# A tower of table lookups and gated pair layers on one core: its 1024-wide products done by seven half-size products in place of eight

## The chip, the cores and the metric

The kernel runs on one core of a Trainium2 chip. Its time is the device time of one execution in microseconds (us). Five engines work side by side, each through its own instructions in order: TensorE (PE, the matrix products), VectorE (DVE), ScalarE (ACT), GpSimd (POOL) and SyncE (SP, which issues DMAs). They meet only at semaphores.

## What is computed

The reference looks up 8 rows of 1024 numbers for each of 2048 samples, one from each of 8 tables. It puts the rows of fields 2 and 3 through two layers (relu, then tanh), and each of the pairs (0,1), (2,3) and (4,5) through a hidden layer of 2048 x 1024 with relu and a second layer. The results are summed with fields 6 and 7, divided by 5, and go through a small top network.

```python
x_not = jnp.take(field_vectors, not_idx, axis=1)                  # fields 2, 3
t = jnp.tanh(jax.nn.relu(x_not @ Wn1 + bn1) @ Wn2 + bn2)
iv = field_vectors.at[:, not_idx, :].set(t)
v = jnp.concatenate([iv[:, pairs[:, 0]], iv[:, pairs[:, 1]]], axis=-1)
pair = jax.nn.relu(v @ W1 + b1) @ W2 + b2                         # and_pairs, or_pairs
h = jnp.concatenate([z, dense_ctx], axis=1)                       # z: the sum, divided
h = jnp.maximum(h @ W_top1 + b_top1, 0.0)
h = jnp.maximum(h @ W_top2 + b_top2, 0.0)
y = h @ W_top3
```

## The kernel before

The kernel multiplies the tables, not the samples: tables 0 to 5 have 1250 rows (table 1: 1000), fewer than 2048 samples. Everything is float32; each operand is split into a part hi, rounded to the format that TensorE multiplies, and the rest lo = x - hi, and each product is made of three matmuls (`three_passes`, lines 809 to 811): hi with hi, hi with lo, lo with hi. A matmul here has a stationary operand of 128 rows by up to 128 columns, loaded first (LDWEIGHTS, PEld), and a moving operand that streams up to 512 columns past it.

The program has four stretches, written as a list of segments (lines 224 to 235):

1. The NOT layers ("columns"): tables 2 and 3, transposed, times Wn1, and the result times Wn2. Units of two pieces of 250 table rows (500 moving columns); the weights are stationary in blocks of 128 x 128. A unit has 8 output blocks, each the sum over 8 blocks of the inner size (kb): 8 x 8 x 3 = 192 matmuls. Each layer has 5 units. ACT evacuates a block with its bias and relu or tanh (line 480) and stores it to DRAM.
2. The half tables ("rows"): each of tables 4, 5, 0, 2 (now after tanh), 3 and 1 times its half of the hidden weights, so that a pair's hidden layer is the sum of two looked-up rows. A piece of 250 table rows is two stationary tiles of 125 rows; the weights move, 512 columns at a time, in two sides: 2 x 2 x 8 x 3 = 96 matmuls a piece, 29 pieces. ACT evacuates (line 486); where the table carries the pair's bias (4, 0 and 2), DVE adds it (line 645).
3. The fold: the second pair layers times W_top1 / 5, in 16 groups of 24 matmuls, 128 stationary columns by 512 moving ones.
4. The top: in 4 chunks of 512 samples, POOL gathers rows by DMA, DVE adds them, PE turns them (line 893) and multiplies them with the folded weights.

In stretches 1 and 2 a layer's weights lie in SBUF as a whole (`w_hi`, `w_lo`); the next layer's blocks overwrite them one by one while the last unit runs: ACT makes hi (line 503), DVE lo (line 333). The pieces go through two buffers: DVE makes x_hi (line 635) and x_lo (line 637). Four PSUM banks take the products in turn.

## Time and profile before

| | |
|---|---|
| median of 3 runs | 1554.71 us (1547.64 to 1557.87) |
| the profiled execution, first to last instruction | 1559.9 us |
| PE busy | 1526.6 us, 98% |
| DVE, ACT, POOL busy | 467.4, 273.0, 174.2 us |
| DMA | 206.09 MB, mean 132 GB/s |

The profile gives no time for that execution besides its span; the span is 5.2 us above the median of the runs. Busy PE time counts a matmul up to its modelled end, which overlaps the next matmul: what a matmul costs is read from the distance of the starts. Engine names are as above; PEld is the loading of stationary operands. "Idle" in a row is the time that the engine waited just before, with what released it.

### The profile page before, as it was taken

How to read it: one execution, taken by the hardware profiler on the slowest of the kernel's cores; microseconds unless marked ns; L12 is line 12 of the kernel's file. 1: busy time of each engine (PE TensorE's matmuls, PEld its weight loads, DVE VectorE, ACT ScalarE, POOL GpSimd, SP SyncE). 2: the span in 40 equal slices, each digit the busy share in tenths (PEclk: the TensorE clock that was granted, in tenths of full speed). 3: DMA queues.
4: the chain of work that ended last, by engine and by line, in shares of the span. 5: the costliest groups of instructions: out<-in, count | busy, mean ns of one | idle time of the engine just before them, and what ended most of it. 6: DMA issues, size and time to landing. Idle time of an engine off the chain costs nothing.

```text
span 1559.9 us, 16328 instructions
## 1 busy us (share of the span) xinstructions
PE 1526.6 (98%) x6764; PEld 1229.7 (79%) x6764; DVE 467.4 (30%) x443; ACT 273.0 (17%) x405; POOL 174.2 (11%) x146
## 2 busy tenths in 40 slices
PE   6999999999999999999999999999999899999998
PEld 5888888888887777777777777777887777787775
DVE  4311122111122231142222331101345544435350
ACT  3111131111221131131111221111112221222121
POOL 0000000000000000000000023200004434435330
PEclk9999999999999999999999999999999999999999
DMA  7422144222243253263222352423216656647440
GB/s 286 159 100 77 69 136 169 104 101 98 76 176 99 72 199 107 73 220 99 99 99 72 109 210 98 131 96 100 94 70 212 202 185 192 203 147 245 137 161 2
DMA packets 72666, 206.09 MB, mean 132 GB/s; under 512 B 6536, under 2 KB 27144, under 8 KB 71584
## 3 DMA queue, kind: packets, MB, share of 16 engines
q1 hardware_dynamic: 16760, 86.86, 16.0%
q0 software_dynamic: 18432, 67.12, 13.5%
q10 hardware_dynamic: 37416, 51.32, 10.0%
q8 instruction: 39, 0.64, 0.2%
q14 instruction: 19, 0.16, 0.0%
HBM read 155.09 MB, written 50.18 MB: 132 GB/s over the span
## 4 chain that ended last, share of the span: by engine, by line
PE 94%; DMA 2%; DVE 2%; POOL 1%; issue 1%; ACT 0%; SPq 0%; POOLq 0%; ACTq 0%; DVEq 0%
PE bank L809 30%; PE bank L811 30%; PE bank L810 30%; PE bank L893 3%; DMA stage<-half,ids_now 2%; PE bank L928 1%; POOL stage L423 1%; DVE stage L748 1%; PE bank L938 0%; DMA stage<-x_pieces_in 0%; DMA stage<-w_blocks_in 0%; DVE stage L757 0%; PE bank L867 0%; PE bank L909 0%; DVE x_lo L771 0%
## 5 line engine op out<-in xcount | busy, mean ns | idle before, releaser
L809 PE MATMUL bank<-x_hi,w_hi 128*128 128x500 f32 (+2 forms) x904 | 356.3, 394 | 13.1 <-DVE w_lo L333 13.1
L809 PE MATMUL bank<-w_hi,x_hi 128*125 128x512 f32 x928 | 365.6, 394 | 0.3 <-DVE w_lo L333 0.3
L810 PE MATMUL bank<-w_lo,x_hi 128*125 128x512 f32 x928 | 365.2, 394 | 0.0
L811 PE MATMUL bank<-w_hi,x_lo 128*125 128x512 f32 x928 | 365.1, 393 | 0.0
L811 PE MATMUL bank<-x_hi,w_lo 128*128 128x500 f32 (+2 forms) x904 | 352.9, 390 | 0.0
L810 PE MATMUL bank<-x_lo,w_hi 128*128 128x500 f32 (+2 forms) x904 | 352.7, 390 | 0.0
L635 DVE CAST x_hi<-stage 128x2000 fp32r<-128x2000 f32 (+1 forms) x57 | 69.3, 1217 | 501.0 <-PE bank L811 482.2
L809 PEld LDWEIGHTS bank<-x_hi,w_hi 128*128 128x128 f32 x904 | 172.6, 191 | 47.3 <-issue 13.6
L809 PEld LDWEIGHTS bank<-w_hi,x_hi 128*125 128x125 f32 x928 | 171.7, 185 | 44.4 <-issue 0.7
L811 PEld LDWEIGHTS bank<-w_hi,x_lo 128*125 128x125 f32 x928 | 171.7, 185 | 43.9
L810 PEld LDWEIGHTS bank<-w_lo,x_hi 128*125 128x125 f32 x928 | 172.2, 186 | 42.9
L811 PEld LDWEIGHTS bank<-x_hi,w_lo 128*128 128x128 f32 x904 | 172.0, 190 | 35.0
L810 PEld LDWEIGHTS bank<-x_lo,w_hi 128*128 128x128 f32 x904 | 172.4, 191 | 34.3 <-issue 0.5
L486 ACT ACTIVATE small<-bank 125x512 f32<-125x512 f32 x116 | 69.2, 597 | 521.7 <-PE bank L811 516.0
L637 DVE TENSOR_TENSOR x_lo<-stage,x_hi 128x2000 fp32r<-128x2000 f32 (+1 forms) x57 | 128.2, 2250 | 2.0
L423 POOL DMA_INDIRECT stage<-half,ids_now x96 | 110.0, 1146 | 159.4 <-PE bank L893 137.1
L480 ACT ACTIVATE small<-bank,columns 128x500 f32<-128x500 f32 x80 | 54.2, 678 | 347.6 <-PE bank L811 347.2
L406 POOL TENSOR_SCALAR stage<-stage 128x1024 f32<-128x1024 f32 x4 | 12.0, 3006 | 899.0 <-DMA stage<-w_blocks_in 899.0
L645 DVE TENSOR_TENSOR small<-small,stage 125x512 f32<-125x512 f32 x60 | 41.5, 692 | 214.9 <-ACT small L486 214.9
L748 DVE TENSOR_TENSOR stage<-stage 128x1024 f32<-128x1024 f32 x64 | 76.8, 1221 | 64.7 <-DMA stage<-half,ids_now 51.0
L333 DVE TENSOR_TENSOR w_lo<-stage,w_hi 128x1024 fp32r<-128x1024 f32 x48 | 57.6, 1222 | 104.1 <-ACT w_hi L503 104.0
L557 ACT ACTIVATE x_hi<-bank 128x512 fp32r<-128x512 f32 x96 | 52.0, 593 | 93.4 <-PE bank L893 93.4
(63 smaller groups left out, 864.5 us busy)
## 6 DMA issues: line engine op xcount, KB each, us to landing
stage<-x_pieces_in SPq DMA_DIRECT2D x29, 1000.0 KB, 5.5
half<-small ACTq DMA_DIRECT2D x116, 250.0 KB
stage<-w_blocks_in SPq DMA_DIRECT2D x52, 512.0 KB, 4.3
hidden_t<-small ACTq DMA_DIRECT2D x40, 250.0 KB
stage<-hidden_t SPq DMA_DIRECT2D x10, 1000.0 KB, 5.2
tanh_t<-small ACTq DMA_DIRECT2D x40, 250.0 KB
stage<-tanh_t SPq DMA_DIRECT2D x10, 1000.0 KB, 4.8
stage<-fold_pieces_in SPq DMA_DIRECT2D x8, 1024.0 KB, 4.8
```

What stands on the lines that cost most here:

```text
L333: engine.tensor_tensor(lo, raw, hi, ALU.subtract).then_inc(w_split, 1)
L423: pool.indirect_dma_start(out=looked[:, slot, j, :], out_offset=None, in_=src, in_offset=bass.IndirectOffsetOnAxis(ap=index.bitcast(U32), ...
L480: act.activation(out_ring[:, ring, 0:2 * COLS], bank[ring][:, 0:2 * COLS], func, bias=columns[:, col + j:col + j + 1]).then_inc(bank_free, 1)
L486: act.activation(src, bank[ring][0:s.tile, :], ACT.Copy).then_inc(bank_free, 1)
L557: act.activation(x_hi[:, cb, 4 * h:4 * h + 4, tile * P:(tile + 1) * P], bank[4 + h][:].rearrange("p (b c) -> p b c", b=4), func).then_inc( ...
L635: dve.tensor_copy(x_hi[:, buffer, :, cols], x_raw(q % 2, s.cols)).then_inc(x_rounded, 1)
L637: dve.tensor_tensor(x_lo[:, buffer, :, cols], x_raw(q % 2, s.cols), x_hi[:, buffer, :, cols], ALU.subtract).then_inc(x_split, 1)
L748: op = dve.tensor_tensor(a, a, b, ALU.add)
L809: pe.matmul(out, s_hi, m_hi, start=start, stop=False)
L810: pe.matmul(out, s_hi, m_lo, start=False, stop=False)
L811: return pe.matmul(out, s_lo, m_hi, start=False, stop=stop)
L893: last = pe.transpose(bank[4 + h][:, b * P:(b + 1) * P], looked[:, slot, 0, kb * P:(kb + 1) * P], identity[:])
```

## The change

Stretches 1 and 2 are written again; fold and top keep their matmuls. A product of two matrices, each cut into 2 x 2 quarters, takes eight products of quarters; one level of Strassen's scheme (in Winograd's form) takes seven, of quarters or of sums of quarters. `PRODUCTS` lists them: the s are sums of the table's quarters, the t of the weights'. The results go into two sets of PSUM banks, A and B, and products 2, 4, 5 and 6 add to what their bank holds; between them the running sums are copied to an SBUF buffer `acc`, and the four result quarters C11, C12, C21, C22 appear after products 1, 5, 6 and 4.

The work is a list of jobs, each a row of slots, one product a slot. A NOT layer has ten pieces: one "left" job (4 slots of two blocks, as before: 192 matmuls) and two "cols" jobs of four pieces (7 slots of 4 tiles of 12 matmuls: 336). A half-table job ("rows") takes two pieces (7 slots of 2 tiles: 168 matmuls) or, where a table has five, one piece by itself, a single (7 slots of 1 tile: 84). In order they are: table 4: pair, single, pair; table 5: pair, single, pair; tables 0 and 2: five pairs; tables 3 and 1: pair, single, three pairs. The bias now goes with tables 5, 3 and 1 (`j.bias`). The stationary tile of a half table is 128 wide: the three columns past 125 are set to zero once.

The operands of slot n are made after the sums of slot n - 3 (RING = 3 buffers). ACT makes every hi, of x also (DVE did that), DVE every lo, the sums of x and those of the NOT weights; POOL sums the half-table weights. At each slot ACT and DVE first do `sums_out`, which waits for that slot's products, and then the operands. The NOT weights are read from DRAM by every job anew, not once a layer. Stores are issued by SP, not by ACT. The loops are written out.

Three places show the order of the instructions.

DVE, at the program's start, before the first matmul (x is a table piece, w a weight block, two blocks in the changed kernel); before, then now:

```order
L614 UNCONDITIONAL_BRANCH
L635 CAST x_hi<-stage 128x8x250 [waits x_landed0]
L637 TENSOR_TENSOR x_lo<-stage,x_hi 128x8x250 [waits x_rounded]
L333 TENSOR_TENSOR w_lo<-stage,w_hi 128x8x128 [waits w_rounded]
L635 CAST x_hi<-stage 128x8x250 [waits x_landed1]
L637 TENSOR_TENSOR x_lo<-stage,x_hi 128x8x250 [waits x_rounded]
```

```order
L1018 TENSOR_TENSOR w_ring0_102<-w_raw_50,w_ring0_102 128x2048 [waits w_rounded]
L1018 TENSOR_TENSOR w_ring1_103<-w_raw_50,w_ring1_103 128x2048 [waits w_rounded]
L1018 TENSOR_TENSOR w_ring2_104<-w_raw_50,w_ring2_104 128x2048 [waits w_rounded]
L990 TENSOR_TENSOR x_ring0_105<-x_raw_49,x_ring0_105 128x2000 [waits x_rounded]
L990 TENSOR_TENSOR x_ring1_106<-x_raw_49,x_ring1_106 128x2000 [waits x_rounded]
L1126 SCALAR_TENSOR_TENSOR b2<-columns 128x8 [waits consts_landed]
```

The first table operand stood ahead of the first weights; now it stands behind three loads of weights, and ACT has the same order.

DVE, in a half table that carries a bias: before, one piece and its four bias sums; now, slots 4 to 6 of a pair that a pair follows (`xq` and `xr` are the next job's table quarters and operands):

```order
L635 CAST x_hi<-stage 128x8x250 [waits x_landed0,products]
L637 TENSOR_TENSOR x_lo<-stage,x_hi 128x8x250 [waits x_rounded]
L645 TENSOR_TENSOR small<-small,stage 125x512 [waits bank_free] x4
L635 CAST x_hi<-stage 128x8x250 [waits x_landed1,products]
L637 TENSOR_TENSOR x_lo<-stage,x_hi 128x8x250 [waits x_rounded]
L645 TENSOR_TENSOR small<-small,stage 125x512 [waits bank_free] x4
```

```order
L1092 TENSOR_TENSOR acc_108<-bank5,acc_108 125x512 [waits u3_made]
L990 TENSOR_TENSOR xr_110<-xq_111,xr_110 128x8x125 [waits x_rounded]
L1095 TENSOR_TENSOR acc_108<-bank4,acc_108 125x512 [waits u2_taken,tile_done]
L1095 TENSOR_TENSOR acc_108<-bank5,acc_108 125x512 [waits u2_taken,tile_done]
L990 TENSOR_TENSOR xr_110<-xq_111,xr_110 128x8x125 [waits x_rounded]
L993 TENSOR_TENSOR xq_111<-xq_111 128x1000 [waits x_split,x_landed3]
L993 TENSOR_TENSOR xq_111<-xq_111 128x1000 [waits x_summed,x_landed2]
L993 TENSOR_TENSOR xq_111<-xq_111 128x1000 [waits x_summed]
L1098 TENSOR_TENSOR acc_108<-bank0,bias_row_113 125x512 [waits stored6,tile_done]
L1098 TENSOR_TENSOR acc_108<-bank1,bias_row_113 125x512 [waits stored7,tile_done]
```

Line 1098 empties the banks that the next job's first products take, and it stands behind an operand and three sums of the next job.

ACT, around the weights of the fold, z (W_top1): before, between the evacuations of table 3; now, in the last job, behind its slot 0:

```order
L486 ACTIVATE small<-bank3 125x512 [waits stored3,products]
L493 DMA half_3<-small 125x512 [waits bank_free]
L503 ACTIVATE z_hi<-stage 128x8x128 [waits w_scaled]
L486 ACTIVATE small<-bank0 125x512 [waits stored0,products]
L493 DMA half_3<-small 125x512 [waits bank_free]
```

```order
L804 ACTIVATE xr_110<-xq_111 128x8x125 [waits tile_done,x_summed] x2
L912 ACTIVATE z_hi_114<-z_raw_128 128x1024 [waits tile_done,z_scaled]
L912 ACTIVATE z_hi_114<-z_raw_128 128x1024 [waits z_scaled] x3
L804 ACTIVATE xr_110<-xq_111 128x8x125 [waits tile_done,x_summed] x2
L804 ACTIVATE xr_110<-xq_111 128x8x125 [waits tile_done,x_landed4]
L894 ACTIVATE fold_x0_116<-fold_raw0_126 128x2048 [waits tile_done,fold_landed0]
```

The four conversions of z now stand together, ahead of the table operands of slots 4 to 6.

The core of the diff (class `Plan` lays out buffers and counts; `place_of` names a place in `acc`; `HOME` the place of a product's weights; `at` the slot, counted from a table's first, behind which half r of product k's weights is made):

```diff
+PRODUCTS = [("x11", "w11", "A"), ("x12", "w21", "B"), ("s2", "t2", "A"), ("s1", "t1", "B"),
+            ("s3", "t3", "A"), ("s4", "w22", "B"), ("x22", "t4", "A")]
...
+        for j in jobs:
+            j.x0 = len(self.x_items)
+            if j is jobs[0] or (j.kind == "rows" and j.before.kind != "rows"):
+                free_after = [-1] * RING
+            for k in range(2 if j.kind == "left" else SLOTS):
+                n, final_slot = (j.n0, j.n0 + 3) if j.kind == "left" else (j.n0 + k, j.n0 + k)
+                ring = len(self.x_items) % RING
+                if j.kind == "rows":
+                    at = n - RING
+                else:
+                    at = max(n - RING, free_after[ring])
+                free_after[ring] = final_slot
+                self.x_at.setdefault(at, []).append((j, k, len(self.x_items)))
+                self.x_items.append((j, k))
...
+            if first.before.kind != "rows":
+                at = {(0, 0): -3, (0, 1): -3, (0, 2): -2, (0, 3): -2, (0, 4): -2, (0, 5): -1, (0, 6): -1,
+                      (1, 0): -1, (1, 1): -1, (1, 2): -1, (1, 3): 0, (1, 4): 1, (1, 5): 2, (1, 6): 3}
+            else:
+                at = {(0, k): k - SLOTS for k in range(SLOTS)} | {(1, 0): -2, (1, 1): -2, (1, 2): -1, (1, 3): 0,
+                                                                 (1, 4): 1, (1, 5): 2, (1, 6): 3}
...
+        jobs = [a_left, *a_steps, b_left, *b_steps]
+        for w, f, bias in ((2, 4, False), (3, 5, True)):
+            jobs += [rows_step(w, (f, 0), (f, 1), bias), rows_step(w, (f, 2), None, bias), rows_step(w, (f, 3), (f, 4), bias)]
+        jobs += [rows_step(4, (0, 0), (0, 1)), rows_step(4, (0, 2), (0, 3)), rows_step(4, (0, 4), (2, 0)),
+                 rows_step(4, (2, 1), (2, 2)), rows_step(4, (2, 3), (2, 4))]
+        jobs += [rows_step(5, (3, 0), (3, 1), True), rows_step(5, (3, 2), None, True), rows_step(5, (3, 3), (3, 4), True),
+                 rows_step(5, (1, 0), (1, 1), True), rows_step(5, (1, 2), (1, 3), True)]
...
+                def sums_of(c):
...
+                    pool.tensor_tensor(raw("t1"), raw("w12"), raw("w11"), ALU.subtract).then_inc(wq_summed, 1)
+                    pool.wait_ge(wq_summed, n + 1)
+                    pool.tensor_tensor(raw("w12"), raw("w22"), raw("w12"), ALU.subtract).then_inc(wq_summed, 1)
+                    pool.wait_ge(w_split, c["count"][0])
+                    pool.tensor_tensor(raw("w11"), raw("w22"), raw("t1"), ALU.subtract).then_inc(wq_summed, 1)
+                    pool.wait_ge(wq_summed, n + 3)
+                    pool.wait_ge(w_split, c["count"][1])
+                    pool.tensor_tensor(raw("w21"), raw("w21"), raw("w11"), ALU.subtract).then_inc(wq_summed, 1)
...
+                def operands_hi(n):
+                    for what, of, k, count in plan.w_at.get(n, ()):
+                        (w_hi_wide if what == "wide" else w_hi_round)(of, k, count)
+                    for j, k, i in plan.x_at.get(n, ()):
+                        x_hi_of(j, k, i)
...
+                for n, (j, k) in enumerate(slots):
+                    sums_out(n, j, k)
+                    operands_hi(n)
+                    if n == LAST:
+                        for i in range(4):
+                            act.wait_ge(z_scaled, i + 1)
+                            if i == 0:
+                                act.wait_ge(tile_done, done[LAST][-1])
+                            act.activation(z_hi[:, 2 * i:2 * i + 2, :], z_raw[:, i], ACT.Copy).then_inc(z_rounded, 1)
...
+                def x_sums_after(j, k):
...
+                    if k == 1:
+                        dve.wait_ge(x_landed[j.x_buf["x21"]], 16 * j.x_load["x21"])
+                        if j.x_free["s3"] is not None:
+                            dve.wait_ge(x_split, j.x_free["s3"][0])
+                        x_sum(q("s3"), q("x11"), q("x21"), ALU.subtract)
+                        dve.wait_ge(x_landed[j.x_buf["x22"]], 16 * j.x_load["x22"])
+                        dve.wait_ge(x_summed, j.sums0 + 1)
+                        x_sum(q("x21"), q("x21"), q("x22"), ALU.add)
+                        dve.wait_ge(x_summed, j.sums0 + 2)
+                        x_sum(q("x11"), q("x21"), q("x11"), ALU.subtract)
+                    elif k == 2:
+                        dve.wait_ge(x_summed, j.sums0 + 3)
+                        dve.wait_ge(x_split, j.x0 + 2)
+                        x_sum(q("x12"), q("x12"), q("x11"), ALU.subtract)
...
+                def sums_out(n, j, k):
...
+                    for tile in range(j.group):
+                        at_tile = j.tiles0 + tile + 1
...
+                        elif k == 4 and j.bias:
+                            free("c22", tile)
+                            dve.tensor_tensor(place("c22", tile), sums_a(tile), bias(1), ALU.add).then_inc(u3_made, 1)
+                        if k == 4:
+                            dve.wait_ge(u3_made, at_tile)
+                            dve.tensor_tensor(place("c22", tile), sums_b(tile), place("c22", tile), ALU.add).then_inc(c22_done, 1)
+                        elif k == 5:
+                            dve.wait_ge(u2_taken, at_tile)
+                            dve.tensor_tensor(place("c12", tile), sums_b(tile), place("u2", tile), ALU.add).then_inc(c12_done, 1)
+                        elif k == 6 and j.bias:
+                            free("c21", tile)
+                            dve.tensor_tensor(place("c21", tile), sums_a(tile), bias(0), ALU.add).then_inc(c21_taken, 1)
...
+                    if n == plan.wide - RING:
+                        dve.wait_ge(x_split, plan.wide_x)
+                        pads = xr[:].rearrange("p r s k (a c) -> p (r s k a) c", a=2)[:, :, TILE:P]
+                        dve.memset(pads.bitcast(F32), 0.0).then_inc(pads_cleared, 1)
+                    operands_lo(n)
...
+                def step_slot(n, j, k):
...
+                    for tile in range(j.group):
+                        b = tile if which == "A" else 4 + tile
+                        count = j.tiles0 + tile + 1
+                        if k < 2:
+                            bank_before(j, tile, b)
+                        elif k == 2:
+                            pe.wait_ge(s1_taken, count)
+                        elif k == 3:
+                            pe.wait_ge(c11_done, count)
+                        elif k == 4:
+                            pe.wait_ge(u2_taken, count)
+                        else:
+                            pe.wait_ge(c22_done, count)
+                        if tile == 0:
+                            pe.wait_ge(x_split, i + 1)
+                            if j.kind == "cols":
+                                pe.wait_ge(w_split, n + 1)
+                            elif j.before.weights != j.weights:
+                                pe.wait_ge(w_split, j.w_count[k])
+                        for kb in range(HALF):
+                            start, stop = k in (0, 1, 3) and kb == 0, kb == HALF - 1
...
-                                side, tile = (j // 2, j % 2) if s.kind == "rows" else (0, j)
-                                rows = slice(tile * s.tile, (tile + 1) * s.tile)
-                                cols = slice(side * WIDE, (side + 1) * WIDE)
-                                out = bank[g % 4][0:s.tile, :]
-                                stationary = x_hi[:, buffer, kb, rows], x_lo[:, buffer, kb, rows]
-                                moving = (w_hi[:, kb, cols], w_lo[:, kb, cols]) if s.kind == "rows" else (z_hi[:, kb, :], z_lo[:, kb, :])
-                            last = three_passes(out, stationary, moving, kb == 0, kb == KB - 1)
-                        last.then_inc(products, 1)
...
+                                cols = slice(tile * P, (tile + 1) * P)
+                                stationary = xr[:, i % RING, 0, kb, cols], xr[:, i % RING, 1, kb, cols]
+                                moving = w7[:, HOME[k], 0, kb, :], w7[:, HOME[k], 1, kb, :]
+                                out = bank[b][:]
+                            last = three_passes(out, stationary, moving, start, stop, partial=True)
+                        last.then_inc(tile_done, 1)
```

## Rows read from the trace of the kernel before

**Rows 1.** The page's part 1: busy us (share) x instructions of each engine.

```profile
PE 1526.6 (98%) x6764; PEld 1229.7 (79%) x6764; DVE 467.4 (30%) x443; ACT 273.0 (17%) x405; POOL 174.2 (11%) x146
```

**Rows 2.** All waits of PE: line, releaser: us in total, times, longest.

```profile
PE bank L893 <- DVE x_lo L771: 13.8, 6, 3.9
PE bank L809 <- DVE w_lo L333: 13.4, 2, 13.1
```

**Rows 3.** Timeline of PE: start us, us, tiles and shapes, first matmuls of stretches.

```profile
21.24 0.39 PE L809 MATMUL bank<-x_hi,w_hi 128*128 128x500 f32 x1
...
451.01 0.40 PE L809 MATMUL bank<-w_hi,x_hi 128*125 128x512 f32 x1
...
1097.66 0.40 PE L809 MATMUL bank<-z_hi,x_hi 128*128 128x512 f32 x1
...
1175.88 0.39 PE L809 MATMUL bank<-z_hi,x_hi 128*128 128x512 f32 x1
```

**Rows 4.** The page's part 5, weight loads: xcount, busy us, mean ns.

```profile
L809 PEld LDWEIGHTS bank<-x_hi,w_hi 128*128 128x128 f32 x904 | 172.6, 191 | 47.3 <-issue 13.6
L809 PEld LDWEIGHTS bank<-w_hi,x_hi 128*125 128x125 f32 x928 | 171.7, 185 | 44.4 <-issue 0.7
```

**Rows 5.** Timeline of the start: start us, us, engine, operation.

```profile
2.15 0.43 SPq L123 DMA_DIRECT2D stage<-x_pieces_in  x1
...
8.40 1.20 DVE L635 CAST x_hi<-stage 128x2000 fp32r<-128x2000 f32 x1 [2.06 <-DMA stage<-x_pieces_in]
...
9.63 2.24 DVE L637 TENSOR_TENSOR x_lo<-stage,x_hi 128x2000 fp32r<-128x2000 f32 x1
10.29 1.06 ACT L503 ACTIVATE w_hi<-stage 128x1024 fp32r<-128x1024 f32 x1
...
14.82 1.06 ACT L503 ACTIVATE w_hi<-stage 128x1024 fp32r<-128x1024 f32 x1 [0.36 <-DMA stage<-w_blocks_in]
```

**Rows 6.** Groups by line and form: xcount, busy us, mean ns, idle before.

```profile
L637 DVE TENSOR_TENSOR x_lo<-stage,x_hi 128x2000 fp32r<-128x2000 f32 x49 | 109.9, 2243 | 1.7
L333 DVE TENSOR_TENSOR w_lo<-stage,w_hi 128x1024 fp32r<-128x1024 f32 x48 | 57.6, 1222 | 104.1 <-ACT w_hi L503 104.0
L645 DVE TENSOR_TENSOR small<-small,stage 125x512 f32<-125x512 f32 x60 | 41.5, 692 | 214.9 <-ACT small L486 214.9
L486 ACT ACTIVATE small<-bank 125x512 f32<-125x512 f32 x116 | 69.2, 597 | 521.7 <-PE bank L811 516.0 <-DVE small L645 5.7
L480 ACT ACTIVATE small<-bank,columns 128x500 f32<-128x500 f32 x80 | 54.2, 678 | 347.6 <-PE bank L811 347.2 <-ACT small L480 0.5
L503 ACT ACTIVATE w_hi<-stage 128x1024 fp32r<-128x1024 f32 x48 | 49.7, 1057 | 40.9 <-DMA stage<-w_blocks_in 28.5 <-ACT small L480 7.3 <-DVE small L645 4.3
L333 POOL TENSOR_TENSOR z_lo<-stage,z_hi 128x1024 fp32r<-128x1024 f32 x4 | 14.6, 3654 | 58.4 <-ACT z_hi L503 58.4
L406 POOL TENSOR_SCALAR stage<-stage 128x1024 f32<-128x1024 f32 x4 | 12.0, 3006 | 899.0 <-DMA stage<-w_blocks_in 899.0
```

**Rows 7.** DMA issues: line, xcount, KB each, median us to landing.

```profile
stage<-x_pieces_in SPq DMA_DIRECT2D x29, 1000.0 KB, 5.5
stage<-w_blocks_in SPq DMA_DIRECT2D x52, 512.0 KB, 4.3
```

**Rows 8.** Windows: us, busy (x) of PE PEld DVE ACT POOL, PEclk, DMA share, GB/s.

```profile
449.00:1098.00 649.00, 648.70 (x2796) 517.47 (x2795) 170.49 (x145) 98.38 (x146) 30.94 (x13) 1.00 0.36 119
...
1170.00:1200.00 30.00, 27.55 (x141) 21.18 (x140) 17.84 (x24) 7.10 (x13) 14.66 (x13) 1.00 0.70 224
...
1238.00:1244.00 6.00, 5.46 (x17) 4.72 (x18) 5.14 (x7) 2.03 (x3) 2.36 (x2) 0.50 0.19 46
```

**Rows 9.** Timeline of PE, two matmuls that waited: [idle before <-releaser].

```profile
1181.54 1.16 PE L893 MATMUL bank<-identity,stage 128*128 128x128 f32 x8 [1.23 <-DVE x_lo L771]
...
1238.54 1.94 PE L893 MATMUL bank<-identity,stage 128*128 128x128 f32 x8 [3.93 <-DVE x_lo L771]
```

More of the change, by code:

```diff
@@ new lines, in table_path, with place_of @@
+        plan = Plan(jobs)
+        slots, done = plan.slots, plan.done
+        LAST = jobs[-1].n0
+        STEP_TILES = jobs[-1].tiles0 + jobs[-1].group
+        X_ALL, SUMS_ALL = len(plan.x_items), jobs[-1].sums0 + 4
+        phase_of_x = {i: at for at, items in plan.x_at.items() for _, _, i in items}
+        phase_of_w = {item[-1]: at for at, items in plan.w_at.items() for item in items}
+        def place_of(j, what, tile):
+            if j.kind == "cols":
+                return {"s1": 0, "c11": 0, "c22": 0, "u2": 4, "c12": 4, "c21": 4}[what] + tile
+            return {"s1": 0, "c11": 0, "u2": 2, "c12": 2, "c22": 4, "c21": 6}[what] + tile
@@ new lines, in table_path @@
+        STORES_OF = {1: "c11", 4: "c22", 5: "c12", 6: "c21"}
+        stores_before, stores = {}, [0] * 8
+        for j in jobs:
+            if j.kind == "left":
+                for m in range(8):
+                    stores_before[id(j), "left", m] = stores[m]
+                    stores[m] += 1
+            else:
+                for k, what in enumerate(("s1", "c11", "u2", None, "c22", "c12", "c21")):
+                    for tile in range(j.group if what else 0):
+                        stores_before[id(j), what, tile] = stores[place_of(j, what, tile)]
+                        if k in STORES_OF:
+                            stores[place_of(j, what, tile)] += 1
+            j.stores_after = list(stores)
@@ new lines, in _ @@
+                for c in plan.rounds:
+                    for name in ("w11", "w12", "w22", "w21"):
+                        free = c["free"][name]
+                        n = plan.wide - 1 - RING if free is None else phase_of_w[free[0]]
+                        w_loads.setdefault(n, []).append((load_round, c, name))
+                sp.sem_inc(y_free, 1)
+                sp.dma_start(bias_row[:], t["bo1"].partition_broadcast(P)).then_inc(bias_landed, 16)
+                first_and = next(j for j in jobs if j.weights == 5)
@@ L862, in bias_product @@
+                for u in range(FOLDS - 1):
+                    for i in range(2):
+                        fold(u, i)
                 def bias_product():
```

991 lines of the change are left out of this document (645 added, 346 removed).

## The prediction

> **What bounds the kernel now.** Read the engines' shares first: PE is busy 1526.6 of 1559.9 us [rows 1]. A busy share alone proves little, since busy spans overlap, so the waits come next: PE waited for another engine eight times, 13.1 us once before its first matmul and 13.8 us in the top, and in the 1098 us of NOT layers and half tables almost never (649.0 us of half tables hold 648.7 busy) [rows 2, 8]. So matmuls set the time there, and the third view prices one by the distance of starts. NOT layers: from 21.24 to 451.01 us stand 79 groups of 24, 1896 matmuls of 500 columns: 226.7 ns each. Half tables: from 451.01 to 1097.66 stand 29 x 96 = 2784 of 512 columns past 125 stationary ones: 232.3 ns. The fold has the same 512 columns past 128 stationary ones: 345 of them from 1097.66 to 1175.88, 226.7 ns [rows 3]. DVE works only 170.5 of the 649 us of half tables and ACT 98.4 [rows 8]: there is room beside PE, but it is room on average; what counts after the change is when each piece is ready.
>
> **Matmuls removed.** A NOT layer has 192 + 2 x 336 = 864 matmuls in place of 960; both layers save 192 x 0.2267 = 43.5 us. The half tables have 29 x 84 = 2436 in place of 2784: at the old price 348 x 0.2323 = 80.8 us less. Their stationary tile becomes 128 wide with 512 moving columns, the fold's form, so I take the fold's 226.7 ns: 2436 x 5.6 ns = 13.6 us more. Together 137.9 us. Here the rule in the Trainium skill, TensorE: Matmul & The Clock Gate, section on weight-path perf modes, can be weighed: fast weight load needs 128 stationary columns and an input that is not FP32. The trace shows the wider load taking 191 ns and the narrower 185 [rows 4], so no faster load, and yet the faster rhythm; by the rule, with these counted as FP32, the 13.6 us would be absent, and the rhythm bears them out.
>
> **The start.** Before, x landed at 8.40, DVE split it, one weight block followed and PE began at 13.1 [rows 2, 5]. Now ACT and DVE take three double blocks of weights ahead of the first x. Five loads of about 1 MB (5072 KB) precede. Before, 1000 KB had landed at 8.37 and 3536 KB at 14.82 (the conversion that waited for it): 393 KB a us, so the fifth lands near 18.7. Behind it stand on ACT the conversion of that block and of x, then DVE's x_lo. ACT takes 597 ns for 512 elements and 1057 for 1024 [rows 6], 0.90 ns each and 0.13 fixed: 1.98 us for 2048, 1.93 for 2000; DVE 2.24. PE begins at 18.7 + 6.15 + 0.25 of hand-overs = 25.1: **+12.0**.
>
> **Inside the NOT layers.** A slot of 48 matmuls lasts 10.9 us, a job of 7 76.2. DVE has in it 7 x (2.24 + 2.29) for lo, 4 x 2.24 and 4 x 2.29 for sums, 12 x 0.69 for results [rows 6]: 58.1 us. ACT about 46. Both fit, but unevenly: the operands of a job's products 0, 1, 2 are made during slots 4 to 6 of the job ahead and take DVE 9.1, 13.5 and 9.1 us. Followed through, product 2's operand is ready 4.5 us before its slot; the lead of two slots hides it. What shows is the job's end: after slot 4, c22 and its biases 2.3, w_hi 2.0, then DVE's 9.1, c12 adds and finishes 3.6, w_hi and x_hi 3.9 put ACT at about 21.5 us after slot 4, where the first C21 bank (0.68) should be empty at 21.8. Two such borders: 1.3 each, **+2.6**; if the queues slip, 4 at each of five borders, 20. Loads: 8 MB in and 4 MB out per job is 157 GB/s, against 224 moved in a stretch of the top [rows 8]; 1000 KB lands in 5.5 us [rows 7], asked for two slots ahead: hidden.
>
> **NOT layers to half tables.** The half-table weights can be asked for only when the last NOT weights are split. After the last slot ACT has four banks (0.7 beyond the slot) and three weight conversions, DVE a backlog of 2 us and three w_lo of 1.22 before the first product's second half is there: **+6**. POOL's sums (four of 3.65 a half, in series [rows 6]) end in time if the weights' 512 KB land at the old 4.3 us [rows 7]; they now come in 1 KB pieces, which the trace does not show; at half the rate it is 14, at best 4.
>
> **Inside the half tables.** A slot is 24 matmuls, 5.44 us, in a pair; 2.72 in a single. Two hand-overs lose their cover. (a) In a single, slot 5 adds to the bank of slot 3, which must have been added to C22: 0.60 or 0.69 take + 0.69 add + 0.2 = 1.5 to 1.6, with nothing between: three singles, 4.7. (b) Where the table has a bias, C21 is emptied by DVE, and the order shows an x_lo and three sums of the next job ahead of it. With 1000 elements at 1.20 us: 0.75 (C12) + 1.20 + 3.60 + 0.69 + 0.4 = 6.6 us after slot 5, whereas the next job is due after 5.44, or 2.72 behind a single. Pair to pair, twice: 1.2 each; single to pair, twice: 3.9 each; out of table 5 three w_lo more (3.66): 10.3 against 5.44, 4.8. Sum 15.0. The single of table 4, without bias: 0.8. Where ACT empties C21 nothing is added. Sum of the stretch: **+20.5**; from 8 (DVE and ACT meet well) to 41 (each twice as long).
>
> **The end of the half tables.** ACT's four conversions of z wait for POOL's scaling, 4 x 3.0 us after the load of 2 MB (about 11 us after the last job's start): near 24.5 us. Behind them stands the x of slot 4, due at 23.8 with the job's own delay of 2; after x_hi, x_lo and the u2 add it comes at 28: **+4**. The fold then waits for C21 of the last slot: **+1.6**. Each of these some 14 waits also drains the pipe, 0.39 - 0.227 = 0.17: **+2.4**.
>
> **The clock.** In the top PE waited 1.23 us at 1181.54 and the stretch kept 1.00; it waited 3.93 at 1238.54, and the six us from 1238 on were granted 0.50 [rows 8, 9], the 1.2 GHz level. Five of the new waits are 3.9 us or more. At the half rate six us lose 3; I take five us in all, from 0 to 15: **+5**. The Trainium skill, same page, section on why this matters, says too that gaps in PE's work bring the lower rate back; by it the sum would carry these five, with which the trace agrees.
>
> **The sum.** Costs 12.0 + 2.6 + 6 + 20.5 + 4 + 1.6 + 2.4 + 5 = 54.1; net 137.9 - 54.1 = 83.8. The profiled span of 1559.9 becomes 1476.1; the runs' median lies 5.2 below that execution, so **1471 us**.
>
> **Rivals.**
> (1) DVE becomes the bound: its three heavy slots of 31.7 us, with 5.5 of adds, exceed 32.6 of PE, and strided or waiting operations of only a tenth more use up the 4.5 us of lead. Then each of four NOT jobs loses about 5 and the half-table borders double: 1471 + 20 + 20 = about 1510. For it: the DVE share of 76% in these jobs and in-order queues. Against: DVE's rows spread little (2243 ns in 49 cases).
> (2) The borders hide: half-table, NOT and clock terms nearly vanish (20.5 to 8, 2.6 to 0, 5 to 0, 6 to 4): 1471 - 22 = 1449. For it: ACT has three quarters of the time free. Against: the order puts sums ahead of C21.
> (3) Padding buys nothing: 125 or 128 is not what makes the fold's rhythm faster, but where its operands lie. The 13.6 us go: 1485. For it: by the weight-load rule of the Trainium skill this is what would happen. For it in the rows: wider loads are no shorter. Against: 500 and 512 columns have one price at 128.
> (4) Slower than before: the lead of two slots is lost in the NOT layers, so that every slot ends with the chain w_hi, x_hi, x_lo (1.98 + 1.93 + 2.24 = 6.2 us) in the open. 36 slots x 6.2 = 223: about 1694. It decides from 83.8 / 36 = 2.3 us a slot. Against: two slots hold 21.8 us, the chain with all its sums 13.5.
>
> **How the numbers follow.** Chances: forecast 0.54, (1) 0.18, (2) 0.12, (3) 0.12, (4) 0.04. The likeliest is 1471. The bounds of the forecast's terms, not all at once, give 1449 to 1509; that holds (2), (3) and most of (1), so the range is 1448 to 1509 and leaves out (4) and half of (1). Within 1% of before, about what a measurement of this kernel can tell from no change, would be 1539 to 1570: no case ends there but a mild (4). Faster by over 1%: 0.94, same 0.02, slower 0.04.
>
> **What would show it.** Right: the half-table matmuls start 226.7 ns apart; PE's first matmul near 25 us; PE waits for DVE's C21 adds (line 1098) five times, for 1 to 5 us; one wait of about 6 at the first half-table job. Wrong: half-table rhythm at 232 ns (3); PE waiting for x_lo or w_lo inside NOT jobs (1); no wait at the biased borders (2); a span with PE idle above 100 us in the first 1000 (4).

## The result and the profile after

The kernel after takes 1513.68 us (median of four runs, 1512.01 to 1513.78), the kernel before beside it 1552.01 us (four runs, 1547.64 to 1557.87): ratio 0.9745, 95% interval 0.9713 to 0.9777. It is faster, by 38 us; 84 us were forecast, and the time lies above the range. The profiled execution has a span of 1510.0 us against 1476.1 forecast and 1559.9 before, so **33.9 us of the forecast gain are missing**, and they have to be found in places.

The engines' shares, part 1 of the page of the kernel after, answer to [rows 1]:

```profile
PE 1411.8 (93%) x6200; PEld 1141.9 (76%) x6200; DVE 825.8 (55%) x753; ACT 506.8 (34%) x593; POOL 270.4 (18%) x178
```

PE lost 115 us of work, but DVE gained 358 and POOL 96, and PE's share fell from 98 to 93%. Where PE stood still, the view of its waits tells (line, releaser: us in total, times, longest); it answers to [rows 2]:

```profile
...
PE bank L1234 <- DVE acc L1098: 21.9, 6, 10.6
PE bank L1234 <- DVE w L1046: 10.2, 3, 9.8
...
PE bank L1234 <- DVE acc L1080: 8.3, 2, 4.2
...
PE bank L1234 <- DVE acc L1086: 5.4, 1, 5.4
PE bank L1234 <- DVE acc L1092: 4.4, 3, 1.5
...
PE bank L1234 <- ACT acc L855: 0.7, 1, 0.7
```

Line 1098 is the biased C21, 1092 the C22 of a single, 1086 the u2 behind z, all three foreseen; line 1046 is w_lo at the first half-table job. Line 1080, the biased S1, was not. The starts of the stretches, from the timeline of PE (idle before in brackets), answer to [rows 3]:

```profile
25.48 0.76 PE L1234 MATMUL bank<-x_ring,w_ring 128*128 128x500 f32 x1 [25.48 <-DVE x_ring L990]
...
434.56 0.77 PE L1234 MATMUL bank<-w,xr 128*128 128x512 f32 x1 [9.85 <-DVE w L1046]
...
593.76 0.50 PE L1234 MATMUL bank<-w,xr 128*128 128x512 f32 x1 [1.51 <-DVE acc L1092]
...
603.48 0.50 PE L1234 MATMUL bank<-w,xr 128*128 128x512 f32 x1 [3.97 <-DVE acc L1098]
...
605.69 0.63 PE L1235 MATMUL bank<-w,xr 128*128 128x512 f32 x1
606.12 0.63 PE L1236 MATMUL bank<-w,xr 128*128 128x512 f32 x1
...
1046.07 0.47 PE L1234 MATMUL bank<-z_hi,fold_x 128*128 128x512 f32 x1 [0.88 <-DVE acc L1098]
```

From 434.56 to 1046.07 are 611.5 us. The 2436 matmuls at 226.7 ns are 552.2 of them; the waits in between (21.9, the 0.3 left of line 1046, 8.3, 5.4, 4.4, 0.7) are 41.0; there remain 18.3, of which some 14 drains of the pipe at the 0.17 of the prediction take 2.4. The clock takes 14.4: in seven stretches granted 0.50, each around a wait, 72 matmuls stand further than 226.7 ns from the next, 63 of them some 427 ns, as at 605.69, and their excess adds up to that. The last 1.5 us stay unassigned. Windows of the kernel after (columns as in [rows 8]: length, busy time of PE, PEld, DVE, ACT, POOL, granted clock, DMA share, GB/s):

```profile
592.50:599.00 6.50, 5.24 (x23) 4.33 (x24) 4.00 (x5) 1.95 (x2) 0.00 (x0) 1.00 0.17 52
604.60:608.00 3.40, 3.40 (x10) 2.63 (x9) 1.65 (x2) 0.00 (x0) 0.00 (x0) 0.50 0.40 88
645.60:659.20 13.60, 5.11 (x12) 4.09 (x13) 13.38 (x10) 2.10 (x2) 4.16 (x2) 0.50 0.20 56
```

Behind the wait of 1.51 us at 593.76 the clock stayed at 1.00; behind that of 3.97 at 603.48 it was 0.50, the 1.2 GHz level, for 3.4 us. Around the one of 10.6 that ended at 654.09 it was 0.50 for 13.6 us, but PE stood still for most of these and only its 12 matmuls behind the wait were slowed.

Why are the waits at a change of weights so long? The timeline of DVE, POOL and PE from table 5 to table 0 (start us, us, engine, operation):

```profile
635.35 3.20 POOL L718 TENSOR_TENSOR wq<-wq 128x1024 f32<-128x1024 f32 x1 [13.29 <-DVE w L1046]
...
638.07 0.69 DVE L1095 TENSOR_TENSOR acc<-bank,acc 125x512 f32<-125x512 f32 x1 [1.18 <-PE bank L1236]
...
638.62 2.41 POOL L720 TENSOR_TENSOR wq<-wq 128x1024 f32<-128x1024 f32 x1
639.22 5.16 DVE L1046 TENSOR_TENSOR w<-wq,w 128x1024 fp32r<-128x1024 f32 x3 [0.46 <-ACT w L829]
...
643.33 3.25 POOL L722 TENSOR_TENSOR wq<-wq 128x1024 f32<-128x1024 f32 x1 [2.30 <-DVE w L1046]
...
644.31 3.33 DVE L990 TENSOR_TENSOR xr<-xq,xr 128x1000 fp32r<-128x1000 f32 x1
...
646.66 3.17 POOL L725 TENSOR_TENSOR wq<-wq 128x1024 f32<-128x1024 f32 x1
647.57 5.87 DVE L993 TENSOR_TENSOR xq<-xq 128x1000 f32<-128x1000 f32 x3
653.35 1.28 DVE L1098 TENSOR_TENSOR acc<-bank,bias_row 125x512 f32<-125x512 f32 x2
...
654.09 0.80 PE L1234 MATMUL bank<-w,xr 128*128 128x512 f32 x1 [10.62 <-DVE acc L1098]
```

Read the two engines against each other. The x_lo that started at 644.31 takes 3.33 us in place of the prediction's 1.20, and it ends at 647.64, 1.06 us after POOL's sum did (643.33 + 3.25 = 646.58). The sum that started at 646.66 takes 3.17 in place of the 2.41 of the row at 638.62, which began before DVE's splits. They take turns, an operation at a time. The C12 add at 638.07, with one input in PSUM, keeps its 0.69 us beside a sum. Over the half tables it is the same: of the 194 splits and sums of 1000 or 1024 columns that DVE started between 400 and 1000 us, 18 took over 1.3 us, up to 3.4, and each of them ran beside a POOL sum. So DVE's x sums reach 653.35, and the last PE wait of this change is 10.6 us, not 4.8. This is a reading of rows; the first three experiments test it.

### The profile page after: what moved, and what is told of

It is laid out like the page before. It is cut to its first block, busy times and chain, and to the rows that moved or that the text cites. A ratio compares the mean times of both kernels' runs of the same rounds, so it can differ in the third digit from the quotient of the medians.

```text
span 1510.0 us, 15591 instructions
## 1 busy us (share of the span) xinstructions
PE 1411.8 (93%) x6200; PEld 1141.9 (76%) x6200; DVE 825.8 (55%) x753; ACT 506.8 (34%) x593; POOL 270.4 (18%) x178
## 4 chain that ended last, share of the span: by engine, by line
PE 74%; issue 12%; DVE 6%; DMA 4%; POOL 2%; ACT 1%; SPq 0%; POOLq 0%; DVEq 0%; ACTq 0%
PE bank L1236 23%; PE bank L1234 23%; PE bank L1235 23%; PE bank L1354 3%; DVE w L1046 2%; DMA looked<-half,ids_now 2%; PE bank L1389 1%; DVE xq L993 1%; DMA fold_raw<-fold_pieces_in 1%; DMA w_raw<-w_blocks_in 1%; POOL z_raw L732 1%; POOL looked L747 1%; DVE looked L1175 1%; DVE xr L990 1%; PE bank L1399 0%
## 5 line engine op out<-in xcount | busy, mean ns | idle before, releaser
L1234 PE MATMUL bank<-w,xr 128*128 128x512 f32 x812 | 323.4, 398 | 50.1 <-DVE acc L1098 21.1
L1235 PE MATMUL bank<-w,xr 128*128 128x512 f32 x812 | 321.4, 396 | 0.0
L1236 PE MATMUL bank<-w,xr 128*128 128x512 f32 x812 | 321.1, 395 | 0.0
L1234 PE MATMUL bank<-x_ring,w_ring 128*128 128x500 f32 x576 | 225.4, 391 | 25.5 <-DVE x_ring L990 25.5
L1236 PE MATMUL bank<-x_ring,w_ring 128*128 128x500 f32 x576 | 229.5, 398 | 0.0
L1235 PE MATMUL bank<-x_ring,w_ring 128*128 128x500 f32 x576 | 224.7, 390 | 0.0
L1234 PEld LDWEIGHTS bank<-w,xr 128*128 128x128 f32 x812 | 156.0, 192 | 88.8 <-DVE acc L1098 23.2
L804 ACT ACTIVATE xr<-xq 128x1000 fp32r<-128x1000 f32 (+1 forms) x112 | 108.1, 967 | 240.1 <-PE bank L1236 198.1
L990 DVE TENSOR_TENSOR xr<-xq,xr 128x1000 fp32r<-128x1000 f32 (+1 forms) x112 | 137.5, 1229 | 90.5 <-ACT xr L804 90.2
L1236 PEld LDWEIGHTS bank<-w,xr 128*128 128x128 f32 x812 | 155.6, 192 | 33.2
L1235 PEld LDWEIGHTS bank<-w,xr 128*128 128x128 f32 x812 | 155.9, 192 | 32.3
L1018 DVE TENSOR_TENSOR w_ring<-w_raw,w_ring 128x2048 fp32r<-128x2048 f32 x36 | 82.5, 2291 | 131.4 <-ACT w_ring L817 131.4
L747 POOL DMA_INDIRECT looked<-half,ids_now x96 | 108.8, 1134 | 233.1 <-PE bank L1354 207.0
L1234 PEld LDWEIGHTS bank<-x_ring,w_ring 128*128 128x128 f32 x576 | 108.7, 189 | 47.7 <-issue 25.4
L1235 PEld LDWEIGHTS bank<-x_ring,w_ring 128*128 128x128 f32 x576 | 109.6, 190 | 27.0
L1236 PEld LDWEIGHTS bank<-x_ring,w_ring 128*128 128x128 f32 x576 | 109.0, 189 | 22.4
L1175 DVE TENSOR_TENSOR looked<-looked 128x1024 f32<-128x1024 f32 x64 | 76.8, 1222 | 63.4 <-DMA looked<-half,ids_now 50.8
L1046 DVE TENSOR_TENSOR w<-wq,w 128x1024 fp32r<-128x1024 f32 x56 | 77.4, 1404 | 44.6 <-ACT w L829 44.6
L993 DVE TENSOR_TENSOR xq<-xq 128x1000 f32<-128x1000 f32 (+1 forms) x64 | 80.9, 1264 | 2.2
```

Source lines behind the costliest of these rows:

```text
L747: pool.indirect_dma_start(out=looked[:, slot, fields.index(f), :], out_offset=None, in_=src, in_offset=bass.IndirectOffsetOnAxis(ap=index. ...
L804: act.activation(x_operand(j, i, 0), x_source(j, k), ACT.Copy).then_inc(x_rounded, 1)
L990: dve.tensor_tensor(x_operand(j, i, 1), x_source(j, k), x_operand(j, i, 0), ALU.subtract).then_inc(x_split, 1)
L993: return dve.tensor_tensor(to, a, b, op).then_inc(x_summed, 1)
L1018: dve.tensor_tensor(ring[:, 1, :], w_wide_source(j, k), ring[:, 0, :], ALU.subtract).then_inc(w_split, 1)
L1046: dve.tensor_tensor(w_round_operand(c, k, 1), w_round_source(c, k), w_round_operand(c, k, 0), ALU.subtract).then_inc(w_split, 1)
```

## Experiments

Twelve runs follow, one of them the kernel after once more. Ratios are to the kernel before, which ran beside each of them: at 1558.8 us beside the tiny sums, C21 by ACT, rows of 512 and no padding, at 1552.6 to 1553.9 beside the others. Spans are set against the two profiled executions of the kernel after, 1510.0 and 1506.6. Its own two medians are 1513.68 and 1509.19, so a difference of some 5 us between runs taken at different times is read from the profiles and not from the times.

**POOL's sums made tiny.**

```
-                    raw = lambda name: wq[:, c["buf"][name], :]
+                    raw = lambda name: wq[:, c["buf"][name], 0:8]
...
+                    pool.memset(wq[:, c["buf"]["t1"], 8:], 0.0).then_inc(pool_cleared, 1)
...
```

> The kernel after, but POOL makes the sums of the half-table weights on 8 of 1024 columns only (the rest of the sums is left out; POOL clears the buffer of the first sum instead, which reads nothing from SBUF); every wait stays. Theory A, DVE and POOL hinder each other: DVE's w_lo and x_lo at the weight changes go from 1.4 to 5.2 us back to 1.20 to 1.22, the four long gaps of PE there (10.2, 4.5, 11.0, 4.6 us) fall to about 6, 0, 5, 0, the half-rate stretches behind them go too, and the run takes about 1490 us (1482 to 1500). Theory B, the gaps come from the length of the in-order queues of ACT and DVE alone, whatever POOL does: gaps as before, 1508 to 1514.

Measured: 1486.13 us, ratio 0.9544 (0.9507 to 0.9580), span 1481.1. Waits of PE, and the same place of the timeline as above:

```profile
PE bank L1236 <- DVE acc L1100: 16.0, 6, 4.7
...
PE bank L1236 <- DVE w L1048: 5.3, 1, 5.3
```

```profile
625.49 0.20 POOL L719 TENSOR_TENSOR wq<-wq 128x8 f32<-128x8 f32 x1
...
628.47 3.50 DVE L1048 TENSOR_TENSOR w<-wq,w 128x1024 fp32r<-128x1024 f32 x3 [0.46 <-ACT w L831]
...
630.91 1.11 POOL L723 TENSOR_TENSOR wq<-wq 128x8 f32<-128x8 f32 x1 [4.95 <-DVE w L1048]
631.88 1.21 DVE L992 TENSOR_TENSOR xr<-xq,xr 128x1000 fp32r<-128x1000 f32 x1
...
633.01 3.73 DVE L995 TENSOR_TENSOR xq<-xq 128x1000 f32<-128x1000 f32 x3
...
637.39 0.79 PE L1236 MATMUL bank<-w,xr 128*128 128x512 f32 x1 [4.67 <-DVE acc L1100]
```

Three splits take 3.50 us for 5.16, x_lo 1.21 for 3.33, three sums 3.73 for 5.87; the wait is 4.7 for 10.6, the one on w_lo 5.3 for 9.8, and the two at line 1080 (8.3 us) are gone from the list. Of 197 splits and sums between 400 and 1000 us only one takes over 1.3 us, by 0.03. (The 5.2 us in the expectation is three splits together.) That is theory A, and 25 to 29 us of span. But POOL is here also a quicker maker of what ACT waits for. Two runs part these.

**POOL reads as long, but is not waited for; POOL is as slow, but reads nothing.** Both start from the tiny sums.

```
 reading: behind each tiny sum, twice (512 columns; scratch lies on dense_w)
+                        pool.tensor_tensor(dense_w[:], scratch, scratch, ALU.subtract).then_inc(held, 1)
...
 slowness: ahead of each tiny sum, five times
+                        pool.memset(scratch, 0.0).then_inc(held, 1)
...
```

> As the run with sums on 8 columns, but behind each small sum POOL makes two useless sums of 512 columns on a buffer of its own in SBUF that nobody waits for (the rest of the weights' sums is left out). The results that ACT waits for come as early as there; POOL reads SBUF as long as in the kernel after. Theory A, POOL's reading holds up DVE's operations with two inputs in SBUF: DVE's x sums and splits at the weight changes grow to 2 us and more again, the long waits of PE come back (about 9, 4, 9, 4 us), 1500 to 1513 us. Theory C, POOL is merely a slow maker of what ACT waits for: nothing comes back, 1480 to 1490 us.

> As the run with sums on 8 columns, but ahead of each small sum POOL clears a buffer of its own five times, which reads nothing from SBUF (the rest of the weights' sums is left out): the results that ACT waits for come about as late as in the kernel after, and POOL reads almost nothing. Theory A: DVE stays at 1.20 us an operation, the waits stay short or grow by the delay alone, 1484 to 1496 us. Theory C: the long waits come back, 1503 to 1514 us.

Measured: 1500.18 us (ratio 0.9649, 0.9611 to 0.9687) with the reading, 1486.40 (0.9561, 0.9522 to 0.9599) with the slowness alone. From the run that reads, groups of POOL and DVE between 390 or 400 and 1000 us, and waits of PE:

```profile
L712 POOL TENSOR_TENSOR dense_w<-dense_w 96x512 fp32r<-96x512 f32 x64 | 84.0, 1313 | 2.5
...
L1059 DVE TENSOR_TENSOR w<-wq,w 128x1024 fp32r<-128x1024 f32 x56 | 78.2, 1417 | 45.3 <-ACT w L842 45.3
```

```profile
PE bank L1247 <- DVE acc L1111: 19.6, 6, 8.2
...
PE bank L1247 <- DVE w L1059: 7.1, 1, 7.1
...
PE bank L1247 <- DVE acc L1093: 5.9, 2, 2.9
```

From the run that only clears, the same groups:

```profile
L712 POOL MEMSET dense_w<- 96x512 f32 x160 | 83.7, 523 | 254.9 <-DVE w L1059 246.5
...
L1059 DVE TENSOR_TENSOR w<-wq,w 128x1024 fp32r<-128x1024 f32 x56 | 67.4, 1222 | 47.5 <-ACT w L842 47.4
```

POOL works 84 us on the added operations in both. Where it reads, w_lo takes 1417 ns again and waits of 7.1, 2.9, 8.2 and 2.9 us stand at the changes; where it writes only, w_lo keeps 1222 ns, every wait of PE between the start and the fold is that of the tiny sums within 0.1 us, and so is the time, within 0.3 us. Theory C falls. With the reading the waits came back by about half: a useless sum lasts 1.3 us, a real one 2.4 alone, and between two of them DVE gets its turn.

**DVE makes the sums itself.** POOL's four operations a half table move to DVE, each behind the w_lo that it waits for. The kernel after ran again beside it as a measure.

> The kernel after, unchanged, as the measure for the three beside it: 1510 to 1518 us.

> The kernel after, but DVE makes the sums of the half-table weights, right behind the splits that they wait for, in place of POOL. Theory A, the two engines hinder each other so much that DVE is free earlier if it does POOL's work itself: eight sums of 1.22 us a table, 9.8 us of DVE more over 16 slots, DVE's other work back at 1.2 us, gaps at the weight changes about 6, 0, 5, 0 us: 1490 us (1484 to 1500). Theory B, the sums are as much in the way on DVE as on POOL: 1505 us or more.

Measured: kernel after again 1509.19 us (0.9705, 0.9668 to 0.9742); with the sums on DVE 1500.21 (0.9652, 0.9611 to 0.9693). Waits of PE:

```profile
PE bank L1236 <- DVE acc L1100: 19.5, 6, 8.2
...
PE bank L1236 <- DVE w L1024: 6.1, 1, 6.1
PE bank L1236 <- DVE acc L1082: 5.9, 2, 2.9
```

Neither expectation: 9 us less, not 20. Without POOL an operation is 1.22 us again, but waits stay at the same changes of weights (6.1, 2.9, 8.2 us): the sums now stand in DVE's own queue there, ahead of the next job's work. Doing POOL's work is cheaper for DVE (1.22 a sum) than waiting for POOL to do it, and not free.

**ACT empties the biased C21.**

```
                         (ACT)
-                        elif k == 6 and j.kind == "rows" and not j.bias:
+                        elif k == 6 and j.kind == "rows":
                             take("c21", tile, c21_taken)
...
                         (DVE)
...
-                            dve.tensor_tensor(place("c21", tile), sums_a(tile), bias(0), ALU.add).then_inc(c21_taken, 1)
+                            dve.wait_ge(c21_taken, at_tile)
+                            dve.tensor_tensor(place("c21", tile), place("c21", tile), bias(0), ALU.add).then_inc(c21_biased, 1)
```

The expectation counts tables by their weights; its change from table 3 to 4 is the one from table 5 to table 0.

> The kernel after, but in the jobs with a bias ACT empties the bank of C21 and DVE adds the bias later in SBUF, so that PE no longer waits for DVE there. Theory A, the DVE queue (x_lo and three sums ahead of C21) makes the waits at the borders of biased jobs: the waits behind line 1098 (21.9 us in 6) go, of which some 10 belong to the change from table 3 to 4, where the new weights keep PE waiting about 5 to 8 us anyway; 12 to 16 us less with the half-rate stretches, about 1499 us. Theory B, the next job's own operands are as late as C21: PE waits for x_lo in its place and the time is 1508 to 1514.

Measured: 1494.48 us, ratio 0.9594 (0.9557 to 0.9632). Waits of PE:

```profile
PE bank L1242 <- DVE acc L1094: 7.2, 1, 7.2
...
PE bank L1242 <- DVE xr L998: 3.7, 1, 3.7
PE bank L1242 <- ACT acc L863: 2.8, 4, 0.8
```

The waits of 21.9 us behind the biased C21 are gone; for them PE waits 3.7 us once for x_lo of table 0's first job and 2.1 us more for ACT. Behind z the wait grew from 5.4 to 7.2, probably because PE comes there earlier now, which no run separates. Theory A; the time is 4.5 us below the expected 1499, no more than the two medians of the kernel after lie apart.

**Rows of 512 in the NOT layers.** The kernel before kept x in rows of 512 elements; the new ring has 500.

```
-        x_ring = [at(f"x_ring{i}", [P, 2, HALF, ROWS2], (RING + i) * SLOT, F32R) for i in range(RING)]
+        x_ring = [at(f"x_ring{i}", [P, 2, HALF, WIDE], (RING + i) * SLOT, F32R) for i in range(RING)]
... (0:ROWS2 of each row is used)
```

> The kernel after, with the x operands of the NOT layers laid out in rows of 512 elements, of which 500 are used, in place of rows of 500. Theory A, the layout of the moving rows makes the mean distance of the NOT layers' matmuls 229.4 instead of 226.7 ns: it falls to 226.7 and 1728 x 2.7 ns = 4.7 us go, 1509 us. Theory B, something else that runs beside them (transfers, or ACT and DVE writing) stretches some of them: the distance stays near 229.4 and the time at 1513 to 1515.

Measured: 1507.19 us, ratio 0.9678 (0.9641 to 0.9716). Windows inside the NOT layers, first of the kernel after, then of this run:

```profile
140.00:240.00 100.00, 100.00 (x437) 82.05 (x437) 61.73 (x40) 54.96 (x56) 0.00 (x0) 1.00 0.65 212
```

```profile
140.00:240.00 100.00, 100.00 (x443) 82.97 (x442) 62.37 (x40) 55.00 (x56) 0.00 (x0) 1.00 0.64 212
```

443 matmuls in 100 us in place of 437: 226 against 229 ns, with the same load of DVE, ACT and DMA. From PE's first matmul to its wait ahead of the half tables are 394.0 us (429.96 - 10.42 - 25.52) in place of 399.2 (434.56 - 9.85 - 25.48). Theory A, by the profile; why rows 2000 bytes apart slow some matmuls, no run here tells.

**The padding taken off, and the padding alone.** In the kernel after the stationary slices and banks go back to 125; in the kernel before they become 128 (each cut shows one line of two).

```
 the kernel after, without padding
-                                cols = slice(tile * P, (tile + 1) * P)
+                                cols = slice(tile * P, tile * P + TILE)
...
 the kernel before, with padding
-                                rows = slice(tile * s.tile, (tile + 1) * s.tile)
+                                rows = slice(tile * s.tile, tile * s.tile + P)
...
```

> The kernel after with the padding undone: the stationary tiles of the half tables have 125 columns again and the banks 125 rows. Theory A, the width alone sets the rhythm: 2436 matmuls 232.3 ns apart in place of 226.7, 13.6 us more, 1527 us. Theory B (rival 3), the rhythm comes from where the operands lie: 226.7 ns as now, 1513 us.

> The kernel before with the padding alone: the stationary tiles of its half tables are read 128 columns wide and fill 128 rows of the bank, of which 125 are used. Theory A, the width sets the rhythm whatever else the kernel does: 2784 matmuls 226.7 ns apart in place of 232.3, 15.6 us less than before, ratio 0.990. Theory B, the rhythm of 226.7 ns in the kernel after comes from its other tiles and banks: ratio 1.000.

Measured: 1521.87 us without padding (ratio to before 0.9776, 0.9738 to 0.9814); the kernel before with padding 1541.97 us, 0.9924 of itself (0.9893 to 0.9956): less than 2%, but clear of 1. A window of half tables, of the kernel after, of it without padding, and of the kernel before with padding:

```profile
700.00:740.00 40.00, 40.00 (x178) 33.14 (x177) 17.09 (x18) 13.34 (x17) 0.00 (x0) 1.00 0.36 115
```

```profile
700.00:740.00 40.00, 40.00 (x173) 31.75 (x172) 17.18 (x17) 12.49 (x16) 0.00 (x0) 1.00 0.33 105
```

```profile
700.00:740.00 40.00, 40.00 (x178) 33.13 (x177) 12.25 (x12) 4.80 (x8) 0.00 (x0) 1.00 0.29 97
```

178 matmuls against 173 in 40 us, whatever the kernel around them: the width sets the pace. Without the padding the half tables last 623.9 us in place of 611.5 and 613.7 (the two executions of the kernel after): 10 to 12 of the 13.6 us, in part because longer slots also shorten waits at their ends (the one on w_lo 9.2 us, not 9.8).

**x first at the start.** The first half of x is converted ahead of all weights, the second behind the first block.

```
+                elif j is jobs[0]:
+                    at = k - RING - 1
```

> The kernel after, but ACT and DVE convert the first half of x ahead of all weights and the second half right behind the first block of weights. Theory A, the order of the conversions alone makes the late start: the second load lands near 11 us, conversion and split of the weights take 2.0 + 2.2, PE begins near 15.5 in place of 25.5, and all ten microseconds stay won, about 1504 us. Theory B, the loads set the pace: PE begins early but then waits between its first slots for the blocks that land later, and less than 5 us are won, 1509 us or more.

Measured: 1502.18 us beside 1509.19 of the kernel after. Timeline of PE:

```profile
15.66 0.78 PE L1236 MATMUL bank<-x_ring,w_ring 128*128 128x500 f32 x1 [15.66 <-DVE w_ring L1020]
...
423.06 0.77 PE L1236 MATMUL bank<-w,xr 128*128 128x512 f32 x1 [9.08 <-DVE w L1048]
```

PE begins 9.8 us earlier, no wait follows in the NOT layers, and the first half-table matmul comes 10.2 us before the 433.29 of the execution beside it. Theory A in the profile; the times of the runs are 7.0 us apart, and the stretch from the fold to the end alone differs by 4 us between the two executions of the kernel after (463.9 and 459.6).

**All together.** x first, rows of 512, C21 by ACT, sums on DVE, and z converted with its scale in one pass of ACT with the second part on DVE; then the same with POOL making the sums again.

> The kernel after with five changes: x first at the start; rows of 512 elements for x of the NOT layers; C21 of jobs with a bias emptied by ACT, its bias added in SBUF; sums of the half-table weights on DVE; ACT converts z with the scale in the same pass and DVE makes its second part, so POOL does nothing for the products. Theory A, the causes are apart and their gains add up: 10 + 5 + 27 + 10 (of C21, what is left when POOL is out) + 5 for z, about 1457 us (1450 to 1470). Theory B, they hide each other, and one wait takes the other's place: 1475 us or more.

> The version with five changes, but with the sums of the half-table weights on POOL again (four changes). Theory A, DVE and POOL hinder each other here too: the gaps at the weight changes grow back by 3 to 4 us at the first and 1 us at the others, with 4 us of clock: 8 to 10 us more than the 1455 of all five, 1463 to 1467. Theory B, with C21 on ACT the delay of DVE is hidden: 1454 to 1458.

Measured: 1455.04 us (1453.95 to 1455.84), ratio to before 0.9358 (0.9324 to 0.9391), and 0.964 of the 1509.19 of the kernel after: it beats both, and it is 2 us below theory A's 1457. With POOL's sums 1466.81 (0.9443, 0.9402 to 0.9485), measured at another time: 11.8 more, inside theory A's 1463 to 1467, though 8 to 10 more were expected. PE's waits in the version with all five:

```profile
PE bank L1244 <- DVE w L1025: 6.3, 1, 6.3
PE bank L1244 <- DVE acc L1083: 5.9, 2, 2.9
PE bank L1244 <- DVE acc L1095: 4.4, 3, 1.5
PE bank L1244 <- ACT acc L834: 2.8, 4, 0.8
PE bank L1244 <- DVE xr L969: 2.5, 1, 2.5
```

Between the start and the fold PE now waits 21.9 us in all.

## Why the prediction was wrong

The 33.9 us, term by term, in us of span (the last column adds up to 34.0, with 0.1 of rounding; the NOT layers took 437.9 us before, 451.01 - 13.1, and 399.2 now):

| term of the sum | forecast | measured | missing |
|---|---|---|---|
| start, PE from 13.1 on | 12.0 | 12.4 | 0.4 |
| matmuls of the NOT layers, 226.7 ns | -43.5 | -38.7 | 4.8 |
| borders of the NOT jobs | 2.6 | no wait | -2.6 |
| NOT layers to half tables | 6 | 9.85 | 3.9 |
| first S1 of tables 5 and 3, line 1080 | 0 | 8.3 | 8.3 |
| C21 at the change from table 5 to 0 | 4.8 | 10.6 | 5.8 |
| z and slot 4 | 4 | 5.4 | 1.4 |
| clock, from the first half-table job on | 5 | 14.4 | 9.4 |
| singles, pair to pair, single to pair, fold, drain | 19.7 | 18.8 | -0.9 |
| rest of the half tables, unassigned but for 0.3 of line 1046 | 0 | 1.8 | 1.8 |
| from the fold to the end | as before, 462.2 | 463.9 | 1.7 |

- **Direction and gross gain: right.** The 137.9 us of matmuls came, but for the 4.8 of the NOT layers. The padding is worth what its rhythm said: 226.7 for 232.3 ns in both kernels, so rival 3 falls.
- **The failed step: "NOT layers to half tables" and "inside the half tables" took DVE's operations at their durations of before**, 1.20 and 1.22 us, and POOL's sums as a matter of their own latency alone (they "end in time if the weights' 512 KB land"). The queues were followed in the right order: with POOL reading next to nothing, the change out of table 5 waits 4.7 us against 4.8 forecast and the entry into the half tables 5.3 against 6. But the sums run just then, DVE's operations with two inputs in SBUF take up to 3.4 us beside them, and that made 3.9 + 8.3 + 5.8 = 18.0 us of waits that the sum did not have. It was told apart from POOL's slowness by the two runs with added operations. The Trainium skill, SBUF — State Buffer, section on who interferes with whom, states it: a DVE instruction with two SBUF inputs contends with a GpSimd instruction that reads SBUF, not with one that only writes it. The trace agrees with both halves (w_lo 1417 ns beside reading, 1222 beside clearing), and with the C adds from PSUM that keep 0.69. The prediction weighed other rules of the Trainium skill and not this one.
- **The clock: mechanism right, size wrong.** Five waits of 3.9 us and more were foreseen, and the prediction's own row had 3 us lost behind one such wait; five would be 15, of which the sum took 5 without giving a reason. Seven came (9.85, 4.1, 3.97, 10.6, 4.2, 3.96, 5.4) and lost 14.4 us, 1.4 to 2.5 each, just inside the bound of 15. In part it follows from the step above: when the sums became tiny, the waits up to the fold fell by some 19 us and the span by 25.5 against the nearer execution.
- **NOT layers: "226.7 ns each" was taken from operands in another layout.** With rows of 512 the stretch takes 394.0 us, and the forecast without its borders was 437.9 - 43.5 = 394.4. Rival 3 had this thought, that where operands lie sets the rhythm, for the wrong stretch.
- **Borders of the NOT jobs: too pessimistic**, 2.6 forecast, none seen.
- **Singles and ordinary biased borders: right**, 1.5 and 3.97 us against 1.5 to 1.6 and 3.9.
- **Rival 1** named a time of 1510 and DVE as the cause, but its mechanism, DVE's load inside the NOT layers and doubled borders, did not occur: no wait in the NOT jobs, and a single-to-pair border of 3.97. Its number came out by another way. Rivals 2 and 4 fell.
- **The range** left out what happened because the durations of one stage were held fixed while the change set a second engine to work beside them; the bounds from 8 to 41 for the inside of the half tables were met (34, with the S1 of line 1080 and without z and fold), and so was that of the clock, just. But the NOT rhythm had no bound, and the range supposed that the terms do not all go up at once. Here one cause lengthened the entry, the S1 and the C21 waits together, and the clock followed them.

## What to carry to other kernels

When a change puts work on an idle engine, price it also by what it does to the operations that run beside it: a duration read from a trace holds only for the company in which it was read. Follow in-order queues as was done here, and then look at the same instants for two engines that take turns; here it paid to give POOL's SBUF sums to DVE. Keep the layout of the operands when the rhythm of matmuls is carried over from the old kernel.
